# The inverse root of a group norm: a power on Pool in place of ACT's root and DVE's reciprocal

## The diff under test

ACT now only adds epsilon to the variances as it copies them from PSUM, under a semaphore of its own. Pool raises the 128 x 128 result to the power -1/2, in two new steps `po0` and `po1`, and its completion is what DVE's product waits for. The reciprocal and both table steps (`ts`, `tt`) are gone. Besides, the semaphore of the first mix is folded into that of the differences, with the same order of work.

```diff
-p3 ve ke dt ls0 mw20 ra0 rd00 ra1 rd01 re ls1 l4 mw21 mw30 rd10 rd11 gt ts ao0 gw sq0 sr0 mw31 ao1 sq1 sr1 he80 kr0 tt rr0 he81 kr1 rr1
+p3 ve ke dt ls0 mw20 ra0 rd00 ra1 rd01 re ls1 l4 mw21 mw30 rd10 rd11 gt ao0 gw sq0 sr0 mw31 ao1 sq1 sr1 he80 kr0 rr0 he81 kr1 rr1
...
-le11 le12 le13 le14 le15 le16 le17 lset rs6 wb7 rb0 rs70 rs71 p3 rm00 gb rs80 rb1 rs81
+le11 le12 le13 le14 le15 le16 le17 lset rs6 wb7 rb0 rs70 rs71 p3 rm00 gb po0 rs80 rb1 po1 rs81
...
+            def roots(u):
+                def step():
+                    pool.wait_ge(done("variances_copied"), u + 1)
+                    part = root[:, u * P:(u + 1) * P]
+                    tensor(part, part, minus_half[:, 0:1].to_broadcast([P, P]), ALU.pow).then_inc(done("roots"), 1)
+                return step
...
             def roots(u):
                 def step():
                     act.wait_ge(done("variances"), u + 1)
-                    activation(root[:, u * P:(u + 1) * P], variance_banks[u][:, 0:P], ACT.Sqrt, bias=epsilon, scale=1.0).then_inc(done("roots"), 1)
+                    activation(root[:, u * P:(u + 1) * P], variance_banks[u][:, 0:P], ACT.Identity, bias=epsilon, scale=1.0).then_inc(done("variances_copied"), 1)
                 return step
...
                     dve.wait_ge(done("roots"), u + 1)
-                    mark(nc.vector.reciprocal(root[:, of], root[:, of]))
                     settle()
                     tensor(of_half(attT, u), of_half(weighted, u), root[:, of].unsqueeze(1).to_broadcast([P, SETS, P]), ALU.mult).then_inc(done("gated"), 1)
```

More of the change, by code:

```diff
@@ L531, in step @@
                     pool.wait_ge(done("mix_amounts"), n - 3 + 1)
-                    pool.wait_ge(done("differences"), DC)
+                    pool.wait_ge(done("differences"), 3)
                     pool.wait_ge(done("mix_added"), DC)
@@ L548, in gate_offsets @@
                        ).then_inc(done("gate_offset"), 1)
-            steps = {"rm00": received, "gb": gate_offsets, "set": set_up, "wset": wide_set_up, "lset": last_set_up}
+            steps = {"po0": roots(0), "po1": roots(1), "rm00": received, "gb": gate_offsets, "set": set_up, "wset": wide_set_up, "lset": last_set_up}
             steps |= {f"rs{n}{u}": one_over_root(n, u) for n in range(9) for u in range(TILES)} | {f"rs{n}": both_roots(n) for n in range(9)}
@@ L837, in _ @@
             steps = {"ve0": self_values, "Le": latents, "lt": lora, "l4": last_lora, "dt": decay, "gt": gate,
-                     "gw": gate_scaled, "te": table_of(ACT.Exp), "tt": table_of(ACT.Tanh), "ts": table_of(ACT.Sqrt), "p3": late_mix(3),
+                     "gw": gate_scaled, "te": table_of(ACT.Exp), "p3": late_mix(3),
                      "ke": own_keys, "ve": copied(A, "vp", "value3", vT3), "re": copied(A, "rp", "receptance", rT3)}
@@ L1130, in first_mix @@
                     difference(c, of).then_inc(done("differences"), 1)
-                    dve.wait_ge(done("differences"), BY_VECTOR_FIRST.index(c) + 1)
+                    dve.wait_ge(done("differences"), 1 if c else 3)
                     if c:
-                        mix_rows(mixed, "l3_maa_x", 1, of).then_inc(done("first_mix"), 1)
+                        mix_rows(mixed, "l3_maa_x", 1, of).then_inc(done("differences"), 1)
             def receptance_mixes():
@@ L1658, in lora @@
                 matmul(half(F, 0), lora_before[:, 0:P], rows_before(0), start=False, stop=False)
-                pe.wait_ge(done("first_mix"), 1)
+                pe.wait_ge(done("differences"), 2)
                 matmul(half(F, 0), w["l3_maa_w1"][:, 1, 0:P], chunks(mixed)[:, 1, :], start=False, stop=True).then_inc(done("late_in_psum"), 1)
```

## The program it belongs to

```python
s0 = state[:, 2:2 + S].reshape(b, H, S, S)              # H = 32 heads of S = 8
...
_, outs = jax.lax.scan(step, s0, xs)
att = jnp.moveaxis(outs, 0, 1).reshape(b, l, E)
a4 = att.reshape(b, l, H, S)
m = jnp.mean(a4, axis=-1, keepdims=True)
var = jnp.mean((a4 - m) ** 2, axis=-1, keepdims=True)
att = ((a4 - m) * jax.lax.rsqrt(var + EPS)).reshape(b, l, E) * gn_w + gn_b
x = x + att * g @ Wo.T
xn2 = _ln(x, ln2_w, ln2_b)
...
x = x + rr * (kk @ ffn_Wv.T)
return x
```

## Where the time went without the edit

| | before |
|---|---|
| time, median of 3 runs | 342.71 us |
| profiled execution: its own time / its span | 342.75 / 341.0 us |
| spans of the 8 cores | 336.4 to 341.0 us |
| busy: PE, DVE, ACT, POOL | 88%, 45%, 37%, 13% |
| chain that ended last, by engine: PE, DVE, ACT, POOL | 73%, 13%, 4%, 2% |
| granted TensorE clock, mean of the slowest core | 0.98 |
| group norm to the end of the last vector operation | 316.7 to 338.8 us |
| ACT's table load for the root / for the tanh | 1.28 us at 313.86 / 1.28 us at 329.95 |
| DVE's reciprocal, 128 columns, twice | 0.94 us each |

### One profiled run, no edit

One profiled execution on the slowest core, in us unless ns is written; L12 is line 12 of the kernel. 1 busy time (PEld: TensorE's weight loads), 2 busy tenths in 40 slices (PEclk: granted clock), 3 DMA queues, 4 the chain that ended last, 5 costly groups with the idle time before them and its releaser, 6 DMA issues.

```text
span 341.0 us, 6674 instructions; the slowest of 8 cores (336.4 to 341.0 us)
## 1 busy us (share of the span) xinstructions
PE 298.5 (88%) x2676; PEld 244.1 (72%) x2676; DVE 153.5 (45%) x365; ACT 124.6 (37%) x364; POOL 45.4 (13%) x88
## 2 busy tenths in 40 slices
PE   0999976999989798998899997989998696998995
PEld 0788865879877687985688865778876595775664
DVE  2247538340148924032544423344441305389944
ACT  0237233326125632613343331244331361445241
POOL 4042026020100001012000003000012201101210
PEclk9999999899999999999999999899999699999999
DMA  6998994031001224928412161043000000000000
GB/s 153 348 255 262 291 267 136 33 92 33 0 31 33 92 65 77 350 99 281 159 36 63 48 210 53 0 135 115 3 18 0 2 0 0 2 0 0 2 1 31
DMA packets 17182, 32.18 MB, mean 94 GB/s; under 512 B 3712, under 2 KB 5248, under 8 KB 16256
## 3 DMA queue, kind: packets, MB, share of 16 engines
q1 hardware_dynamic: 17008, 31.70, 30.9%
q10 hardware_dynamic: 144, 0.07, 0.1%
HBM read 31.49 MB, written 0.26 MB: 93 GB/s over the span
## 4 chain that ended last, share of the span: by engine, by line
PE 73%; DVE 13%; ACT 4%; issue 3%; DMA 3%; POOL 2%; SPq 0%; DVEq 0%; POOLq 0%
PE bank L1545 9%; PE bank L1608 8%; PE bank L1412 7%; PE bank L1530 7%; PE bank L1423 6%; PE bank L1276 4%; PE bank L1528 4%; PE bank L1596 3%; PE bank L1564 3%; PE bank L1685 3%; DMA first_weights<-in_l_wck 2%; PE bank L1398 2%; DVE first_weights L1052 1%; PE bank L1358 1%; POOL kv L454 1%
## 5 line engine op out<-in xcount | busy, mean ns | idle before, releaser
L1530 PE MATMUL bank<-ring,ctxT 128*128 128x256 f32 x128 | 32.6, 396 | 2.1 <-ACT kv L683 2.1
L878 DVE TENSOR_TENSOR stream<-bank,with_bias 128x256 f32<-128x256 f32 x16 | 6.6, 424 | 60.2 <-PE bank L1423 40.9
L1528 PE MATMUL bank<-ctxT,ring 128*128 128x256 f32 x128 | 30.3, 383 | 2.8 <-DVE front L971 1.6
L1545 PE MATMUL bank<-hT,first_weights 128*128 128x256 f32 x128 | 32.7, 400 | 0.0
L1608 PE MATMUL bank<-first_weights,front 128*128 128x256 f32 x128 | 30.7, 383 | 1.6 <-ACT front L707 1.6
L1530 PEld LDWEIGHTS bank<-ring,ctxT 128*128 128x128 f32 x128 | 24.3, 196 | 6.7 <-ACT kv L683 3.4
L1528 PEld LDWEIGHTS bank<-ctxT,ring 128*128 128x128 f32 x128 | 23.4, 190 | 6.6 <-DVE front L971 1.9
L1545 PEld LDWEIGHTS bank<-hT,first_weights 128*128 128x128 f32 x128 | 24.2, 198 | 4.2 <-issue 0.4
L1608 PEld LDWEIGHTS bank<-first_weights,front 128*128 128x128 f32 x128 | 23.3, 190 | 5.3 <-ACT front L707 2.6
L695 ACT ACTIVATE front<-bank,shift 128x65 f32<-128x65 f32 x64 | 19.3, 315 | 16.3 <-DVE shift L1088 16.3
L707 ACT ACTIVATE front<-bank 128x256 f32<-128x256 f32 x32 | 10.5, 381 | 40.1 <-PE bank L1596 40.1
(11 more groups left out here) (237 smaller groups left out, 537.3 us busy)
## 6 DMA issues: line engine op xcount, KB each, us to landing
ring<-in_wk SPq DMA_DIRECT2D x16, 256.0 KB, 4.9
ring<-in_wv SPq DMA_DIRECT2D x16, 256.0 KB, 6.0
first_weights<-in_wq SPq DMA_DIRECT2D x16, 256.0 KB, 5.6
first_weights<-in_wo SPq DMA_DIRECT2D x16, 256.0 KB, 7.0
first_weights<-in_l_w SPq DMA_DIRECT2D x2, 1024.0 KB, 16.2
second_weights<-in_l_mlp_w SPq DMA_DIRECT2D x2, 1024.0 KB, 10.1
second_weights<-in_l_w_fc SPq DMA_DIRECT2D x2, 1024.0 KB, 8.1
rows<-in_rows SPq DMA_DIRECT2D x1, 1024.0 KB, 9.2
```

The lines of the kernel that those rows point to most:

```text
L1528: last = matmul(half(bank, part), weights[:, k, part * WIDE:(part + 1) * WIDE], in_order(k), start=(k == 0), stop=(k == DC - 1))
L1530: last = matmul(half(bank, part), context[:, k, part * P:(part + 1) * P], weights[:, k, :], start=(k == 0), stop=(k == DC - 1))
L1545: last = matmul(half(Q, e), wq[:, p, k, e * WIDE:(e + 1) * WIDE], h(k), start=(k == 0), stop=(k == DC - 1))
```

## A guess before measuring

The last 22 us, a group-norm chain over PE, ACT, Pool and DVE, was taken as the bound: 342.7 + 34.7 is 377.4, plus 2.5 for slower matmuls, giving 380.0 us, range 357 to 393.

## On the chip

Change in run time: +12.8%.

| | before | after |
|---|---|---|
| time, undisturbed runs | 342.12, 342.33, 342.71 us | 386.17, 386.43 us |
| ratio | | 1.128, 95% interval 1.125 to 1.1315 |
| profiled execution: its own time / its span | 342.75 / 341.0 us | 386.43 / 384.6 us |
| busy, POOL | 45.4 us | 86.9 us |
| granted TensorE clock, mean of the slowest core | 0.98 | 0.929 |

The change makes the kernel slower by 12.8%.

A forecast was written before the change was run, and what follows sets the result against it.

The forecast's parts named there:

- the loss would be in evaluating the power, a price for each column: Group norm, Pool: the cost is the power itself, not the transfer; each further column costs about 0.13 to 0.15 us.
- a cost of starting: Other side: one-to-two-column step is start cost; 128 columns cost 0.8 us more than reciprocal-free product, time 342.5 us; within 2%: 0.08.
- The size of the power: Pool, each group-norm tile: 128 columns estimated at 17 to 19.6 us, taken as 18.5.
- both powers add in full: Two group-norm tiles: +17.1 and +17.6 us both add, as the second variance waits for the first tile's product.
- The clock: PE idle during each power: 2.5 us allowed on average for slower matmuls behind it, raising 377.4 to 380 us.
- What the change removes: Per tile: ACT's root becomes an equal-size copy, no gain; DVE's 0.94 us reciprocal goes; ACT's two table loads are worth nothing.

## Looking back

### Why the prediction was right, and where it was short

The main cause: each of the two powers of 128 columns takes Pool 20.8 us, where the way from ACT's root over DVE's reciprocal to the product took 1.9 and 1.4 us before. Both lie in full on the path that sets the end, which adds 39.2 us to it; the matmuls behind them then run at half the clock for 4.1 us more. With a plain product in place of the power, all else kept, the kernel took 343.3 us, beside 344.5 for the kernel before on the same chip. The kernel with the powers took 386.3 us, beside 342.3 for the kernel before.

- That the loss would be in evaluating the power, a price for each column: right. The step from one column (572 ns) to two (702) was read as a slope, not as a cost of starting. Two sizes so close together can't tell these apart, so up to then it was a judgement; sizes of 16, 64 and 128 columns bore it out, with 2.91, 10.59 and 20.77 us. The product of the same shape took 0.40 to 0.46 us, at most 0.004 us a column with its start counted in; the power takes some 48 times as long. The Trainium skill (GPSIMD Engine Reference, 3.1 Elementwise) counts a plain operation with two inputs on Pool at about 2.6 cycles per element, a small price too.
- The size of the power: the term of the sum that was most too small. The prediction took 18.5 us for 128 columns, from 0.13 to 0.15 us a column; the measured slope is 0.159, and the instruction 20.8 us. Two small sizes, 0.13 us apart, were carried on over 126 more columns, so that an error of 0.02 us in the step became over 2 us in each power, 4.5 us in both.
- That both powers add in full: right. With the power on the first tile alone, and a plain product on the second, the span was 20.9 us longer than with products on both; the second power added 22.0. The second variance is made only behind the first tile's product, as DVE and PE take their lists in order.
- The clock: that the matmuls behind each power would be slower was right, the size was not. 2.5 us were allowed for both, with the remark that no row shows what idle time does to PE's clock; it cost 4.1. During each power PE executed nothing for 19 us and more, and the granted clock was 0.50 to 0.56 in the stretches behind, where the projection took 2.08 us in place of 1.07 and 1.09. With PE kept at work on matmuls that nobody needs, the clock stayed at 1.00 and 4.15 us came back. So says the Trainium skill (TensorE: Matmul & The Clock Gate, Part 1): TensorE's slow state is the default one, and activity releases it; its two states, 1.2 and 2.4 GHz, are the 0.50 and 1.00 of these traces.

The trace of the kernel before did have such rows, and the remark overlooked them. PE had waited 3.30 us for DVE ahead of the matmuls at 267.14 us, and the 5 us from 268 on, with PE busy, ran at 0.50 (windows of that kernel, with the same columns as above):

```profile
260.00:264.00 4.00, 3.43 (x30) 2.46 (x20) 0.12 (x1) 0.94 (x3) 0.89 (x3) 1.00 0.00 0
264.00:268.00 4.00, 0.86 (x4) 0.68 (x4) 2.55 (x11) 0.13 (x1) 1.15 (x2) 0.80 0.00 0
268.00:273.00 5.00, 4.83 (x23) 4.61 (x22) 0.69 (x2) 2.82 (x7) 1.13 (x3) 0.50 0.01 3
273.00:277.00 4.00, 4.00 (x37) 4.00 (x36) 0.00 (x0) 2.14 (x9) 0.00 (x0) 0.97 0.00 0
```

PE's 4.83 us of work at half the clock are worth 2.4 at the full one, so this wait lost 2.4 us more. Two other waits of that kernel, 3.04 us to 58.45 and 2.43 us to 210.78, have windows of 2 us at 0.55 and 0.60, and at 0.50 and 0.70, behind them, by which each lost about 1.5 us. For two powers that is an estimate of 3.0 to 4.8 us; 4.1 were measured.

- What the change removes: the table loads, 1.28 us each, were rightly held to be worth nothing, as ACT had idle time around them. The Trainium skill (ScalarE: Activation LUTs, What ACT_TABLE_LOAD costs) has 1283 ns for the load itself, and the trace agrees. The reciprocals, 0.94 us each, were counted as part of the way that the power replaces. The prediction had the reciprocal in the chain of waits for 0.87 us; that is so for the first tile alone. On the second the chain ran over PE's channel keys, 1.97 us from 327.10 to 329.07, while DVE made reciprocal and product beside them. With both loads and both reciprocals gone and a plain product on Pool, the stretch from ACT's operation on the first variance to the end was 0.45 us shorter, though DVE's products began 0.8 and 0.5 us earlier: PE still had other matmuls ahead of the projection in its list.
- The terms together: 380.0 us were predicted and 386.3 measured. Of the gap, 4.5 us are the powers, 1.6 the clock, and 0.3 a later start of the whole stretch, which is chance: the cores differ by more than that in when they come to it. Both terms that missed were too small, so neither made good for the other.

### What to carry to other kernels

Before moving an operation to another engine, price it there for its width: a function that costs 0.6 us on one column is no guide to 128 columns, so look for two sizes in the trace and read the slope, leaving room for its error when it is carried far. Removing table loads and a reciprocal pays only where they stand in the chain that ends last. A long wait on another engine can have a second price where PE has nothing to do in it: the matmuls directly behind the wait ran at half the clock here, 3.8 us of them behind the first power and 5.7 behind the second, and those after them at the full one. Look for such a wait in the trace of the kernel before, and price the new one by it: in these traces PE's waits of 2.4, 3.0, 3.3, 9 and 19 us were followed by slow matmuls, and one of 1.9 us was not.

### What was new about the hardware

- Pool's power -1/2 on f32 took 0.159 us for each further column of 128 partitions, 0.57 us for one and 20.8 us for 128; a product of 128 columns with the same broadcast operand took 0.43 us. Other exponents were not run.
- Work that nobody needs made the kernel faster: 84 matmuls of 128x256, 42 during each power and 18.3 us of PE's time each lot, brought the ratio to the kernel before from 1.128 down to 1.114 and the end of the kernel from the first product on from 43.5 to 39.3 us, as the granted clock then stayed at 1.00.
